# Inverse softmax row sums: spread through DRAM and multiplied in by GpSimd, instead of transposed and spread by TensorE

**Trace summary.** The page is one execution under the profiler, slowest core; times in us unless marked ns, Lnnn a source line. Parts: engine busy times, 40 slices in busy tenths (PEclk is TensorE's granted clock), DMA queues, the critical chain, the costliest instruction groups (busy, mean ns, idle before and its releaser), DMA issues.

```text
span 2962.2 us, 85189 instructions
## 1 busy us (share of the span) xinstructions
PE 2847.3 (96%) x30272; PEld 2274.6 (77%) x30272; DVE 1979.7 (67%) x3601; ACT 2088.7 (71%) x3716; POOL 392.2 (13%) x492
## 2 busy tenths in 40 slices
PE   6999999999999999999999999999999999999998
PEld 5888777887778877788777887778777787777875
DVE  5667766777566775677756776567765677656774
ACT  4777766777667775677756777667775677757774
POOL 1101300113001130001200022001220012200000
PEclk9999999999999999999999999999999999999999
DMA  7432432324332243333432334422343223432321
GB/s 240 130 83 74 121 111 80 85 73 119 113 86 78 74 119 114 84 79 82 114 111 80 78 85 112 117 78 72 92 132 98 76 71 94 137 88 58 80 66 44
DMA packets 235501, 283.41 MB, mean 96 GB/s; under 512 B 38544, under 2 KB 133904, under 8 KB 234288
## 3 DMA queue, kind: packets, MB, share of 16 engines
q1 hardware_dynamic: 235056, 277.63, 33.8%
HBM read 120.19 MB, written 23.07 MB: 48 GB/s over the span
## 4 chain that ended last, share of the span: by engine, by line
PE 79%; issue 8%; ACT 5%; SPq 4%; POOL 2%; DVE 2%; DMA 1%; ACTq 0%; DVEq 0%; POOLq 0%
PE blockT L532 23%; PE side L498 16%; PE o_acc L548 15%; PE scores L573 15%; PE side L514 6%; SPq L357 3%; ACT probs L693 2%; PE side L509 1%; ACT probsT L658 1%; PE scores L514 1%; POOL hT_lo L943 1%; PE side L502 1%; ACT v_sb L650 1%; ACT raw L644 1%; DMA q_stack<-part_lo 0%
## 5 line engine op out<-in xcount | busy, mean ns | idle before, releaser
L851 DVE CUSTOM_DVE_ANT_0 scores<-scores,adj_sb 128x1024 f32<-128x1024 f32 x1024 | 1259.1, 1230 | 792.7 <-PE scores L573 779.7
L693 ACT ACTIVATE probs<-scores,neg_max 128x1024 f32<-128x1024 f32 x1024 | 1143.4, 1117 | 192.2 <-DVE neg_max L851 150.5
L532 PEld LDWEIGHTS blockT<-ident,probs 128*128 128x128 f32 x8192 | 978.8, 141 | 273.9 <-issue 61.8
L532 PE MATMUL blockT<-ident,probs 128*128 128x128 f32 x8192 | 1178.8, 274 | 7.4 <-ACT probsT L658 4.5
L658 ACT ACTIVATE probsT<-blockT 128x512 f32<-128x512 f32 x1280 | 762.6, 600 | 559.6 <-PE blockT L532 535.5
L573 PE MATMUL scores<-k_stack,q_stack 128*128 128x512 f32 x2048 | 728.5, 437 | 36.1 <-ACT probs L693 27.7
L498 PE MATMUL side<-hT_hi,w_part 128*128 128x512 f32 x1488 | 638.3, 434 | 5.0 <-DVE rT L753 3.6
L861 DVE COPY probsT<-blockT 128x512 f32<-128x512 f32 x768 | 526.5, 686 | 116.8 <-PE blockT L532 98.8
L548 PE MATMUL o_acc<-probsT,v_sb 128*32 128x128 f32 x16384 | 501.1, 274 | 0.2 <-ACT probsT L658 0.2
L548 PEld LDWEIGHTS o_acc<-probsT,v_sb 128*32 128x32 f32 x16384 | 432.3, 110 | 43.6 <-issue 43.0
L573 PEld LDWEIGHTS scores<-k_stack,q_stack 128*128 128x128 f32 x2048 | 335.8, 189 | 164.6 <-issue 71.8
(11 more groups left out here) (66 smaller groups left out, 859.3 us busy)
## 6 DMA issues: line engine op xcount, KB each, us to landing
xbuf<-in_x SPq DMA_DIRECT2D x128, 256.0 KB, 3.3
adj_sb<-in_adj SPq DMA_DIRECT2D x64, 512.0 KB, 4.5
k_stack<-part_hi SPq DMA_DIRECT2D x504, 64.0 KB, 2.0
k_stack<-part_lo SPq DMA_DIRECT2D x504, 64.0 KB, 2.0
q_stack<-part_hi SPq DMA_DIRECT2D x504, 64.0 KB, 2.0
q_stack<-part_lo SPq DMA_DIRECT2D x504, 64.0 KB, 2.0
out<-xbuf SPq DMA_DIRECT2D x64, 256.0 KB, 2.0
w_part<-wk_split SPq DMA_DIRECT2D x31, 512.0 KB, 5.0
```

The source lines that it names most:

```text
L532: last = nc.tensor.transpose(blockT[:, half_of, n * P:(n + 1) * P], probs[:, step % RING, mi * P:(mi + 1) * P], ident[:, :])
L693: nc.scalar.activation(probs[:, s % RING, :], scores[:, s % 2, :], ACT.Exp, bias=neg_max[:, g % 2, t * J + j:t * J + j + 1], scale=-1.0, a ...
L851: nc.vector.tensor_tensor_reduce(out=scores[:, s % 2, :], in0=scores[:, s % 2, :], in1=adj_sb[:, t, :], scale=-2.0, scalar=BIG, op0=ALU.ad ...
```

**Starting point.**

- profiled execution, time / span: 2964.05 us / 2962.2 us
- granted TensorE clock, mean: 0.996 of full speed
- PE (TensorE) busy: 2847.3 us, 96%
- PEld (weight loads, overlapping PE): 2274.6 us, 77%
- DVE (VectorE) busy: 1979.7 us, 67%
- ACT (ScalarE) busy: 2088.7 us, 71%
- POOL (GpSimd) busy: 392.2 us, 13%
- hardware DMA queue: 235056 packets, 277.63 MB, 33.8% of 16 engines
- a 64 KB transfer within the core, issue to landing: 2.0 us
- GpSimd product of 128 x 512 (`part_lo`): 1282 ns

**Computes.**

```python
h = jnp.maximum(_layernorm(x, axis=-1), 0.0)
q, k, v = (split_heads(h @ W.T) for W in (Wq, Wk, Wv))      # 8 x 16 x 1024 x 32
a = jnp.einsum('bhnd,bhmd->bhnm', q, k) * 512 ** -0.5 + (adj + adj)[:, None]
row_nonzero = jnp.any(a != 0, axis=-1, keepdims=True)
a = jnp.where(row_nonzero, a, -jnp.inf)
p = jax.nn.softmax(a, axis=-1)
p = jnp.where(jnp.isnan(p), 0.0, p)
o = jnp.einsum('bhnm,bhmd->bhnd', p, v)
out = x + o.transpose(0, 2, 1, 3).reshape(B, N, D) @ Wo.T
```

**Modification.** The units `rT` and `rB`, the matrices `pick` and the split of the inverse sums into two parts are left out. VectorE still computes the inverse sums (128 x 16 for half a group) in three steps at fixed ticks. A transfer writes them to DRAM transposed, 2048 elements of 4 bytes; four transfers, one for each head, read them back, each repeated over 32 partitions, into `spread` (128 x 512). GpSimd multiplies `spread` into `oT`, and the output products wait for that. The ticks of the other side units are given in an explicit table. In the tail all eight output units follow one another, the first four on the half that was scaled earlier.

```diff
@@ -38,45 +38,26 @@
 RETIRE_AT = {"ACT": {0: (0, 1), 1: (0, 1)}, "DVE": {0: (0, 1), 1: (0, 1)}}
 
 
-SMALL = ("v", "rT", "rB", "hT")
-
-
-GAP = (1, 2, 2, 2)
-
-
 def plan():
 
-    orders = {}
-    orders[0] = [(("q", 1), 1), (("o", 0), 0), (("o", 1), 0), (("rT", 1), 9), (("rB", 1), 13), (("k", 0), 0),
-                 (("o", 2), 0), (("vT", 0), 0), (("v", 0), 0), (("o", 3), 0), (("k", 1), 0), (("o", 4), 0),
-                 (("vT", 1), 0), (("v", 1), 0), (("o", 5), 0), (("q", 0), 0), (("rT", 0), 46), (("rB", 0), 48),
-                 (("o", 6), 0), (("o", 7), 0)]
-    orders[1] = [(("q", 1), 0), (("rT", 1), 9), (("rB", 1), 13), (("k", 0), 0), (("vT", 0), 0), (("v", 0), 0),
-                 (("k", 1), 0), (("rT", 0), 42), (("q", 0), 44), (("rB", 0), 0), (("vT", 1), 0), (("v", 1), 0)]
-    orders[2] = orders[1]
-    orders[3] = [(("q", 1), 0), (("hT", 0), 0), (("hT", 1), 0), (("hT", 2), 0), (("hT", 3), 0), (("rT", 1), 0),
-                 (("k", 0), 0), (("hT", 4), 0), (("hT", 5), 0), (("hT", 6), 0), (("hT", 7), 0), (("rB", 1), 0),
-                 (("k", 1), 0), (("vT", 0), 0), (("v", 0), 0), (("rT", 0), 0), (("q", 0), 0), (("rB", 0), 0),
-                 (("vT", 1), 0), (("v", 1), 0)]
-    at_tick = {0: (0, 1, 0, 0, 0, 2, 1, 1), 1: (1, 1, 0, 1, 0, 0, 1, 1), 2: (1, 1, 0, 1, 0, 0, 1, 1),
-               3: (1, 1, 1, 1, 1, 0, 1, 1)}
-    at_tick[0] = (2, 1, 2, 2, 1, 0, 2, 2)
+    tables = {
+        0: {("q", 1): (0, 1, 1, 1), ("o", 0): (3, 3, 4, 4), ("o", 1): (7, 7, 9, 9), ("o", 2): (11, 11, 12, 13),
+            ("k", 0): (15, 15, 16, 16), ("vT", 0): (19, 19, 19, 21), ("v", 0): (22,), ("o", 3): (25, 25, 26, 27),
+            ("k", 1): (29, 29, 31, 32), ("o", 4): (34, 34, 35, 37), ("vT", 1): (40, 40, 41, 41), ("v", 1): (42,),
+            ("o", 5): (44, 46, 46, 47), ("q", 0): (48, 48, 49, 50), ("o", 6): (52, 54, 54, 55),
+            ("o", 7): (57, 58, 58, 59)},
+        1: {("q", 1): (0, 3, 8, 8), ("k", 0): (11, 15, 19, 19), ("vT", 0): (23, 25, 27, 30), ("v", 0): (32,),
+            ("k", 1): (34, 35, 39, 39), ("q", 0): (47, 49, 51, 51), ("vT", 1): (55, 55, 57, 59), ("v", 1): (62,)},
+        3: {("q", 1): (1, 1, 2, 3), ("hT", 0): (5,), ("hT", 1): (8,), ("hT", 2): (10,), ("hT", 3): (12,),
+            ("k", 0): (16, 18, 18, 19), ("hT", 4): (22,), ("hT", 5): (24,), ("vT", 0): (26, 27, 28, 30),
+            ("hT", 6): (31,), ("v", 0): (32,), ("hT", 7): (35,), ("k", 1): (38, 39, 40, 41),
+            ("q", 0): (47, 48, 49, 49), ("vT", 1): (51, 51, 54, 55), ("v", 1): (59,)}}
+    tables[2] = tables[1]
     parts = []
     for g in range(G):
-        tick, left = 0, at_tick[g][0]
-        for unit, soonest in orders[g]:
-            count = 1 if unit[0] in SMALL else 4
-            if tick < soonest:
-                tick, left = soonest, at_tick[g][soonest % 8]
-            for p in range(count):
-                while left == 0:
-                    tick += 1
-                    left = at_tick[g][tick % 8]
-                parts.append((g * SLOTS + tick, g, unit, p, p == count - 1))
-                left -= 1
-            tick += GAP[g] if unit[0] == "o" else 2
-            left = at_tick[g][tick % 8]
-        assert tick <= SLOTS + 1, (g, tick)
+        for unit, ticks in sorted(tables[g].items(), key=lambda kv: kv[1][0]):
+            for p, tick in enumerate(ticks):
+                parts.append((g * SLOTS + tick, g, unit, p, p == len(ticks) - 1))
     return parts
 
 
@@ -86,7 +67,7 @@
...
 NORM_AT = [tuple(2 * SLOTS + 17 + 8 * t + n for n in (0, 1, 3)) for t in range(4)] + [
-    tuple((G - 1) * SLOTS + (14, 17, 20, 25)[t - 4] + n for n in (0, 1, 3)) for t in range(4, T)]
-INVERT_STEPS = 5
+    tuple((G - 1) * SLOTS + (15, 18, 22, 27)[t - 4] + n for n in (0, 1, 3)) for t in range(4, T)]
+INVERT_AT = {0: (36, 37, 38), 1: (4, 5, 6)}
+WRITE_AT = {0: 40, 1: 8}
+SPREAD_AT = {0: 46, 1: 16}
+SCALE_AT = {0: 54, 1: 30}
...
         def end_bank(unit):
-            return score_bank(unit[1]) if unit[0] == "o" else side[:, :]
+            return score_bank(unit[1])
+
+        def half_ready(b, tick, first, table):
+
+            g, group_tick = tick // SLOTS, tick % SLOTS
+            halves = []
+            if group_tick == table[0]:
+                halves.append((g, 0, (b * G + g) * 2))
+            if group_tick == table[1] and not (first and g == 0):
+                halves.append(((g - 1) % G, 1, (b * G + g) * 2 - 1))
+            return halves
 
         def bodies(eng, body, tail):
...
+            def write_rows(c, h):
+
+                sp.wait_ge(r_ready, h + 1)
+                apart(sp, h + 1)
+                wait_apart(sp, r_spread, h * 16 * J)
+                sp.dma_start(r_dram[c].rearrange("c p -> p c"), rinv[:, :], allow_slow_non_contiguous=True
+                             ).then_inc(r_written, 16)
+
+            def spread_rows(c, h):
+
+                sp.wait_ge(r_written, (h + 1) * 16)
+                apart(sp, (h + 1) * 16)
+                wait_apart(sp, o_scaled, h)
+                for j in range(J):
+                    rows = r_dram[c].rearrange("(t j) q -> j t q", j=J)[j]
+                    sp.dma_start(spread[j * HD:(j + 1) * HD, :, :],
+                                 rows.unsqueeze(0).to_broadcast([HD, 4, P])).then_inc(r_spread, 16)
+
             def store_y(b, t, index):
-                wait_apart(sp, side_retired, index + 1)
+                sp.wait_ge(side_retired, index + 1)
+                apart(sp, index + 1)
                 sp.dma_start(out[b, t * P:(t + 1) * P, :], xbuf[:, t % 4, :]).then_inc(y_stored[t % 4], 16)
...
+                    for _, c, h in half_ready(b, tick, first, WRITE_AT):
+                        write_rows(c, h)
+                    for _, c, h in half_ready(b, tick, first, SPREAD_AT):
+                        spread_rows(c, h)
...
-                elif kind == "rT":
-                    wait(pe, r_ready, b * G * 2 + g * 2 + c + 1)
-                    last = nc.tensor.transpose(bank[0:32, 0:P], rinv_parts[:, :].bitcast(F32), ident[:, :])
-                elif kind == "rB":
-                    for i in range(4):
-                        last = nc.tensor.matmul(bank[:, i * P:(i + 1) * P], pick[:, i, :], rT[:, :],
-                                                start=True, stop=True)
                 elif kind == "o":
                     if p == 0 and c == 0:
                         wait(pe, wo_loaded, 16)
+                    if p == 0:
+                        wait(pe, o_scaled, b * G * 2 - 1 + c // 4)
                     last = nc.tensor.matmul(bank[:, :], oT[:, p, c * P:(c + 1) * P], wo_sb[:, p, :],
...
-                elif kind == "rT":
-                    dve.wait_ge(side_computed, index + 1)
-                    nc.vector.tensor_copy(rT[:, :], bank[0:32, 0:P]).then_inc(side_retired, 1)
-                elif kind == "rB":
-                    dve.wait_ge(side_computed, index + 1)
-                    dve.wait_ge(o_brought, (b * G + g) * 2 + c + 1)
-                    o_half = oT[:, g % G, c * D:(c + 1) * D]
-                    nc.vector.tensor_tensor(o_half, bank[:, :], o_half, ALU.mult).then_inc(side_retired, 1)
...
-            def invert(b, g, c, transposed, step):
-
-
-                half_index = (b * G + g) * 2 + c
+            def invert(g, c, h, step):
+
+
                 cols = slice(16 * c, 16 * c + 16)
-                rinv_hi = rinv_parts[:, 0:16]
-                rinv_lo = rinv_parts[:, 16:32]
-                rinv = rinv_lo.bitcast(F32)
                 if step > 0:
-                    dve.wait_ge(r_step, half_index * 5 + 1 + step)
+                    dve.wait_ge(r_step, h * 3 + 1 + step)
+                    apart(dve, h * 3 + 1 + step)
                 if step == 0:
-                    dve.wait_ge(exp_done, (b * G + g) * T * J + 16 * (c + 1))
-                    wait(dve, side_computed, transposed)
-                    nc.vector.reciprocal(rinv, row_sum[:, g % 2, cols]).then_inc(r_step, 1)
+                    dve.wait_ge(exp_done, (h + 1) * 16)
+                    apart(dve, (h + 1) * 16)
+                    wait_apart(dve, r_written, h * 16)
+                    nc.vector.reciprocal(rinv[:, :], row_sum[:, g % 2, cols]).then_inc(r_step, 1)
                     nc.vector.tensor_scalar(keep[:, :], neg_max[:, g % 2, cols], 0.0, None,
                                             ALU.not_equal).then_inc(r_step, 1)
                 if step == 1:
@@ -791,11 +794,7 @@
                     nc.vector.scalar_tensor_tensor(keep[:, :], row_sum[:, g % 2, cols], float(N), keep[:, :],
                                                    ALU.is_lt, ALU.max).then_inc(r_step, 1)
                 if step == 2:
-                    nc.vector.tensor_tensor(rinv, rinv, keep[:, :], ALU.mult).then_inc(r_step, 1)
-                if step == 3:
-                    nc.vector.tensor_copy(rinv_hi, rinv).then_inc(r_step, 1)
-                if step == 4:
```

(103 more changed lines are left out.)

**After the run.** Slower: a run takes 7.6% more time than it did.

The changed kernel takes 3191.65 us (median of 4 runs, 3178.44 to 3204.98) against 2965.81 us: 1.076 times as long, 95% interval 1.0733 to 1.0786. It is 226 us slower, where 2922 us, 42 us faster, was forecast. The profiled execution is the slowest of the four, 3204.98 us, with a span of 3202.5 us and a mean granted clock of 0.962 (before: 0.996).

A forecast was written before the change was run, and what follows sets the result against it. TensorE was taken to bound the kernel: 45 us of work, about 10 us of waits and 2.6 us in the tail, less about 12 us of new waits, stated as about 42 us saved, gave 2922 us, range 2902 to 2950 us.

The forecast's parts named there:

- TensorE bounds the kernel, and what leaves it is gained: Where the change acts, TensorE is busy for 96% of the span, so work and waits taken from it count.
- the transpose and the four small products: TensorE work removed per half group: 0.11 us plus 0.59 us, 0.70 us for each of 64, 45 us.
- 10 us of waits to the good: TensorE waits tied to the removed units, over the whole kernel, would go: about 10 us saved.
- 12 us to the bad: About 12 us comes back as new TensorE waits, since ticks without a side part already wait for the exponentials.
- 2.6 us in the tail: In the tail the span from 2942.43 to 2945.01 us goes, provided that the new route is ready.
- The GpSimd products are off the path: GpSimd gains 64 products of 128x512, about 1.3 us each, off the critical path.
- The tail hides the new route: In the tail, two dependent transfers and a GpSimd product fit behind 14.00 us of output products, even at several times that.
- the writes as a cheap transfer: In the tail, the route's two dependent transfers were priced at 2.0 us each, the page's figure for 64 KB.
- The rival: Inverse-sum writes hold the one transfer queue over 20 us; about 3000 us; any slower end had chance 0.07.
- the rival's picture of late stacks: Stacked k and q behind the writes come late; TensorE waits about a microsecond per half group more than it saves.

**Why the prediction was wrong.**

The main cause of the measured outcome is how the inverse sums are written to DRAM: 64 times, 2048 elements of 4 bytes side by side in 8 KB. With the same bytes written in runs of 64 bytes (so that the division got them in the wrong order) and nothing else changed, the kernel took 2876.6 us instead of 3191.7 us. These writes cost 315 us; all the rest of the change together gains 88 us.

- **TensorE bounds the kernel, and what leaves it is gained.** Right. The prediction priced the transpose and the four small products at 0.70 us for each of 64 half groups, 45 us, with 10 us of waits to the good, 12 us to the bad and 2.6 us in the tail; these terms add up to 45 us, though it gives the sum as 42 us. With contiguous writes and the side units in their old ticks the kernel took 2922.7 us, 43 us less than the 2965.6 us of the kernel before beside it. The total fits better than its parts: TensorE's busy time fell by 36 us, not 45, and its idle time by 4.5 us, where the waits had been set at 2 us to the bad.
- **The new ticks.** The change also moved the side units that stay to other ticks, and the prediction gave that nothing. They are worth 46 us: 2922.7 us with the old ones, 2876.6 us with the new ones. The sum was short by this, on the side that the outcome does not show.
- **The GpSimd products are off the path.** Right: with them the kernel still reached 2876.6 us, with GpSimd busy for 16% of it.
- **The tail hides the new route.** Right even in the slow kernel: the last write went out at 3169.66 us, its reads at 3180.00, and GpSimd's product, 1.26 us long, started at 3183.41, just in time for the second half of the output products at 3185.22. The tail gained 1.6 us, not 2.6: the second half now waits 0.78 us for a sum of VectorE.
- **The step that failed: the writes as a cheap transfer.** The prediction priced them like a 64 KB transfer (2.0 us), asked only whether the result comes in time, and in its sum set what they do to everything else at nothing. In the tail, where SyncE does nothing else, such a write needed 10.3 us until its reads could go out; in runs of 64 bytes 1.4 us. And while it is under way the other transfers nearly stand still: in one stretch of 6 us after such a write the core moved 16 GB/s, and the load of 512 KB behind it took about 11.8 us, where the median in the kernel before was 4.2 us. TensorE then waited 3.5 us, elsewhere up to 5.7 us at a stretch, and after this gap its granted clock was 0.61 over 4 us. Over the whole kernel its mean clock was 0.962 instead of 0.996, and it was idle for 290 us instead of 115 us. The whole term measured 315 us.
- **The rival was the right one, with a wrong mechanism and too small a price.** It had the writes hold up one queue for over 20 us and named 3000 us, at a chance of 7% for any slower end. The elements were through after 1.0 to 1.5 us; what came behind them was slow. The order in the queue is the smaller part: with the writes on ScalarE's queue the kernel still took 3119.7 us. With the writes three ticks later, so that the weights for q go ahead of them, it took 3103.9 us, and TensorE waited 122.1 us for the stacks of q instead of 81.3 us for the weights. There the rival's picture of late stacks did come true, because SyncE waited up to 10.9 us for a write to land before it issued them.

What makes such a write costly is that the elements are dense. In single runs, added alone to the kernel before, with nobody reading them, the writes cost 169 us (3133.5 us); the same 2048 packets with 512 bytes from one to the next cost nothing (2964.7 against 2964.6 us). In the changed kernel they cost more, 315 us. There 23 of the 31 loads for q are issued within 3.3 us behind a write, and 88 us went when the writes were moved by three ticks. How the rest of the difference comes about is not shown.

Slow transfers are not the only way in which they cost. With the writes alone added to the kernel before, TensorE waited only 2 us for transfers, but 65.3 us for ScalarE's copies `probsT`, and ScalarE and VectorE themselves waited 97 and 77 us in their largest such rows for an event that the profile puts down to nothing it knows ("remote"). Such waits occur in every run with dense writes, nearly all within 12 us of one, and in none without. Whether a signal between engines or something else is late there was not tested.

The Trainium skill, in DMA: Bandwidth & Descriptors, section Specifications, gives 512 B as the least transfer at full rate and says that below it the transfer engine reads, modifies and writes. No run here shows the read and the second write. The runs agree in part: dense 4-byte writes are very costly, but spaced ones of the same size weren't, so the size alone does not tell the cost. The section Issuing engines are not separate DMA queues of the same page says that transfers from different engines run on the same 16 transfer engines; the run with the writes on ScalarE's queue agrees: it still took 3119.7 us, and loads on SyncE's queue close behind a write took 12 to 14 us.

Open: whether the slow part is within a line of the memory or in the small region as a whole, why the slow phase lasts about 8 us, and what the "remote" and "issue" waits behind a write are. The dense writes with the spacing varied between 4 and 512 bytes were not tried.

**What to carry to other kernels.**

Price a transfer by its packets and by where they fall, and not by its bytes: a transposed write of 8 KB cost 4.9 us of kernel time each here, while the same 8 KB in runs of 64 bytes landed in 2.0 us and left the loads for q at 4.3 us. When a change adds a transfer off the critical path, ask what else is in flight in the 10 us behind it, in all queues, instruction loads included, and what the issuing engine holds back while it waits for the landing. And when a change moves work and also retimes what is left, run the two apart: here each was worth about 45 us, and the 315 us of the writes hid both.

**What the runs showed of the hardware.**

- 2048 element writes of 4 bytes into 8 KB of DRAM leave the queue in 1.0 to 1.5 us (about 8 ns each, on 16 engines), but in the 8 us from the first of them packets of all queues are slow: 2048-byte packets 607 ns on average against 121 ns, single ones up to 7.1 us.
- Instruction loads share that fate, with up to 5.4 us for one packet of 16 KB (2.0 us at most in the kernel before). The Trainium skill, in Runtime: NRT & Kernel Launch, section Instruction fetch mechanics, says that each sequencer loads its instructions through a DMA queue of its own. This trace agrees only as far as it lists these packets apart from the kernel's transfers, under two queues, q8 and q14; it shows no queue for each engine.
- TensorE's idle time that the profile calls "issue" was 77.8 us, 50.5 us of it ahead of `o_acc`, and nearly all of it behind such a write. Only 9 of its 77 gaps overlap an instruction load, so these loads do not explain it.
- ScalarE and VectorE waited for "remote" events only in the runs with dense writes: 73 times in the kernel before with the writes alone, at most 7.9 us at a time.
- The same 4-byte packets with 512 bytes between their addresses left the kernel's time unchanged to 0.1 us.
